# Third pass of a graph kernel: the order of two ScalarE steps in each group of edges

**Profiler page.** How to read it: one execution, slowest core, us unless ns; L and a number is a source line. 1 busy time by engine, 2 the same in 40 slices (tenths; PEclk the granted TensorE clock), 3 DMA queues, 4 the chain that set the end, 5 groups by cost and what they waited for, 6 DMA issues and landing times.

```text
span 8415.8 us, 220341 instructions
## 1 busy us (share of the span) xinstructions
PE 6049.0 (72%) x66486; PEld 5226.7 (62%) x66486; DVE 4514.3 (54%) x20344; ACT 3255.6 (39%) x9247; POOL 5895.8 (70%) x6108
## 2 busy tenths in 40 slices
PE   4999998888997666666666666666666656666665
PEld 4888887777886555555555555555555545556655
DVE  7777777777777333333333333333333357776677
ACT  3444444444445222222222222222222236665565
POOL 6777777777775777777777777777777755555554
PEclk7999999999998555555555555555555579898898
DMA  3222222222225444444444444444444466666665
GB/s 115 60 61 60 60 61 60 60 60 60 60 60 141 117 120 119 119 119 120 119 119 119 119 119 119 119 120 120 120 120 120 120 162 197 195 198 191 190 199 151
DMA packets 942732, 982.31 MB, mean 117 GB/s; under 512 B 295532, under 2 KB 789478, under 8 KB 942442
## 3 DMA queue, kind: packets, MB, share of 16 engines
q0 software_dynamic: 248592, 517.70, 23.6%
q1 hardware_dynamic: 353577, 294.08, 12.2%
q10 hardware_dynamic: 340530, 170.14, 7.4%
HBM read 782.42 MB, written 202.27 MB: 117 GB/s over the span
## 4 chain that ended last, share of the span: by engine, by line
POOL 48%; issue 25%; PE 11%; DVE 7%; ACT 6%; DMA 1%; DVEq 1%; POOLq 0%; ACTq 0%; SPq 0%
POOL arena L627 35%; POOL arena L639 12%; ACT arena L1107 5%; PE psum L935 4%; DVE arena L1592 2%; PE psum L805 2%; PE psum L755 2%; PE psum L923 1%; DMA arena<-in_x_dram,idx 1%; PE psum L741 1%; DVE arena L1249 1%; DVE arena L1323 1%; DVEq L1335 0%; ACT y_all L1040 0%; DVE acc L1155 0%
## 5 line engine op out<-in xcount | busy, mean ns | idle before, releaser
L627 POOL DMA_INDIRECT arena<-table,idx x4040 | 3849.1, 953 | 1717.4 <-issue 1127.9
L639 POOL DMA_INDIRECT arena<-in_x_dram,idx x1944 | 1888.3, 971 | 625.9 <-issue 604.4
L1005 ACT ACTIVATE arena<-psum 128x294 bf16<-128x294 f32 x2608 | 1086.9, 417 | 1323.4 <-PE psum L741 1190.5
L869 PE MATMUL psum<-ident,arena 128*40 128x128 f32 x3248 | 760.4, 415 | 1081.4 <-DVE arena L1249 1081.4
L1514 DVE TENSOR_TENSOR arena<-psum,arena 128x512 f32<-128x512 f32 x404 | 279.5, 692 | 2163.8 <-DMA arena<-table,idx 2151.8
L877 PE MATMUL psum<-arena 40*128 40x64 f32 x6464 | 1402.9, 408 | 0.2
L805 PE MATMUL psum<-arena,y_all 128*128 128x96 bf16 x15876 | 1390.8, 210 | 0.0
L877 PEld LDWEIGHTS psum<-arena 40*128 40x128 f32 x6464 | 1347.8, 317 | 43.9 <-ACT arena L1073 11.7
L805 PE MATMUL psum<-arena 128*128 128x96 bf16 x7938 | 1266.4, 211 | 0.0
L869 PEld LDWEIGHTS psum<-ident,arena 128*40 128x40 f32 x3248 | 437.5, 145 | 1281.5 <-issue 1129.7
L805 PEld LDWEIGHTS psum<-arena,y_all 128*128 128x128 bf16 x15876 | 1161.1, 101 | 38.0
(11 more groups left out here) (226 smaller groups left out, 8051.1 us busy)
## 6 DMA issues: line engine op xcount, KB each, us to landing
edge_rows<-arena ACTq DMA_DIRECT2D x404, 384.0 KB, 3.3
arena<-edge_rows SPq DMA_DIRECT2D x404, 384.0 KB
arena<-src_lo SPq DMA_DIRECT2D x406, 192.0 KB
arena<-table,idx POOLq DMA_INDIRECT x4040
arena<-in_x_dram,idx POOLq DMA_INDIRECT x1944
arena<-x_pad SPq DMA_DIRECT2D x162, 64.0 KB
x_part<-arena ACTq DMA_DIRECT2D x162, 64.0 KB
table<-arena SPq DMA_DIRECT2D x14, 672.0 KB, 4.9
```

Source lines behind the costliest of these rows:

```text
L627: pool.indirect_dma_start(out=place[:, s, u, :], out_offset=None, in_=table, in_offset=bass.IndirectOffsetOnAxis(idx[:, s, u:u + 1], 0)).t ...
L639: pool.indirect_dma_start(out=rows0[:, k % SLOTS0, u, :], out_offset=None, in_=x, in_offset=bass.IndirectOffsetOnAxis(idx0[:, q:q + 1], 0) ...
L869: last = nc.tensor.transpose(oh_psum(at % 2)[:, u * P:(u + 1) * P], onehot[:, at, u, :], ident[:, :])
L1005: nc.scalar.activation(cnt[:, half * HALF:(half + 1) * HALF, j * SPAN:(j + 1) * SPAN], psum[:, j % RING, 0:HALF * SPAN].rearrange("p (h d) ...
```

**Timings so far.**

| what | before |
|---|---|
| time, median of 3 (lowest, highest) | 8415.68 us (8413.22, 8416.91) |
| profiled execution: time, span | 8417.6 us, 8415.8 us |
| granted TensorE clock, mean of the span | 0.723 |
| busy share of the span: PE, DVE, ACT, POOL | 72%, 54%, 39%, 70% |
| third pass, 7300 to 7700 us: PE, DVE, ACT, POOL busy | 273.63, 282.00, 243.21, 209.91 us of 400 |
| mean of one instruction: scaling (L1107), sums copy (L1119), selection (L1592) | 316, 278, 314 ns |

**Task.**

```python
xt = x @ conv_w
msg = xt[row_f] * norm[:, None]        # norm = dinv[row] * edge_weight * dinv[col]
out = jax.ops.segment_sum(msg, col_f, num_segments=n)
return out + conv_b
```

**Modification.** In each group ScalarE now waits for the weights of the next group and scales that group's one-hots first, and then waits for this group's products and copies its sums. The instructions and their number stay the same.

```diff
                 for s in range(SLOTS):
                     copy_meta(b * (SLOTS * UNITS) + (s + AHEAD) * UNITS, s + AHEAD)
+                    scale(c * SLOTS + (s + 2), (s + 1) % SLOTS)
                     act.wait_ge(p2.used, c * SLOTS + (s + 1 + SLOTS))
                     act.wait_ge(s_turned, c * SLOTS + (s + 1))
                     nc.scalar.activation(sums_sb[:, s % 2, :], psum[0:TALL, s % 2, 0:C], ACT.Copy).then_inc(s_copied, 1)
-                    scale(c * SLOTS + (s + 2), (s + 1) % SLOTS)
```

**Outcome.** Change in run time: +1.4%.

The changed kernel takes 8528.33 us (8519.36 to 8533.73); the ratio to the kernel before is 1.0137, interval 1.0121 to 1.0153, so it is slower by about 114 us (the kernel before took 8414.45 us beside it), 1.13 us for each of the 101 rounds. Its profiled execution has a span of 8517.5 us, 101.7 us above that of before.

What follows compares the result with a forecast made beforehand. The prediction took a ring of waits between engines, plus each round's seam, as the bound. Seam +0.75 and last turn +0.4 give +1.15 us over 101 rounds, +116 us; with 15 us for the clock, 8545 us, range 8465 to 8640.

Steps and rivals of the forecast that it cites:

- the turn waits for the copy and the copy for the scaling: Third pass: TensorE runs the turn of group s before the products of s+1, so these wait for scaling and copy too.
- the seam grow by 0.75 us: Between rounds: copy and turn, which ran while VectorE selected weights, now follow the scaling, +0.75 us a round.
- the last turn of a round wait 0.4 us longer: End of each round: the last turn waits for one more scaling and copy, about +0.4 us.
- inside the round nothing is gained: Between groups of a round: a new ring over two groups takes 6.8 us, 3.4 a group, against 3.39 before.
- The ring: Inside a round: look-up, selection, scaling, copy, turn, products and next look-up form a loop of waits spanning two groups, 6.8 us.
- the 6.8 of the forecast: Inside a round: estimated time of the new ring over two groups, gaps included, 6.8 us.
- the sum of the order: Whole round: longer seam plus later last turn, +1.15 us in each of 101 rounds, +116 us.
- the order's cost in rounds at half speed: Rounds where TensorE runs at half speed: the new order costs an estimated +1.3 us each.
- 15 us for a clock that may fall further: TensorE at the seam: a longer idle stretch may lower its clock further, 15 us added in all.
- The other side: Inside rounds: weights ready early, scaling hidden wholly behind products, a round 1.5 us shorter, 8265 us; chance of faster 0.10.

**Why the forecast of the time held and several of its terms did not.**

The forecast was 8545 us; 8528 was measured. The outcome has two causes of about the same size. The first is the order: TensorE works in order, the turn of a group stands ahead of the next group's products, and the turn waits for a copy that ScalarE now makes only after the next scaling. That costs 0.51 us in each of 101 rounds at full clock. The second is the clock: TensorE then also idles in longer pieces, its clock falls oftener, and that costs another 0.56 us a round. With TensorE's idle stretches filled by extra small products in both kernels, so that both run at a granted clock of 1.00 in the stretch looked at, a round took 14.00 us in the old order and 14.51 in the new; without filler it took 15.00 and 16.07.

A round has four slots, 0 to 3, one for each group. Its seam is the stretch from the end of the turn of slot 3 to the products of slot 1.

- The forecast said that TensorE works in order, and that the turn waits for the copy and the copy for the scaling. Right. In the trace after, the chain goes scaling, copy, turn, products, and the products at the seam start 0.66 us after the scaling that they need, with a copy and a turn between; before they started 0.12 us after it. The Trainium skill, page "TensorE: Matmul & The Clock Gate", "Part 2: What happens when you issue a matmul", says that only weight loads are pulled ahead and that the matmuls themselves stay in program order; the trace agrees: the products of slot 1 start 0.36 us after the turn that waited (7788.92 to 7789.28).
- It let the seam grow by 0.75 us, 0.4 for the copy and 0.35 for the turn. Right in kind, too large: 5.01 to 5.55 us in a full-speed round, 0.54. Copy and turn take 0.30 and 0.36 there, and the 0.12 us from scaling to products that they replace was not taken off. With the new order in slot 0 alone, the slot of this copy and turn, the time from the products of slot 0 to those of slot 1 grew by 0.5 us like for like (4.83 to 5.32).
- It let the last turn of a round wait 0.4 us longer. That measured 0.43.
- It held that inside the round nothing is gained, 3.4 us a group as before. Wrong. Two groups took 6.32 us instead of 6.77. The ring was seen rightly (products, look-up, selection, scaling, copy, turn, products), but its terms add up to about 6.1 us, and the 6.8 of the forecast needs 0.7 us of gaps, where the trace leaves 0.2. With the new order in the two middle slots alone, a round at full speed lasted 13.65 us against 14.00, and the kernel took 8296 us, 1.4% less than before.
- So the sum of the order was put at +1.15 us a round (116 us), and it is +0.51 (52 us).
- It put the order's cost in rounds at half speed at +1.3 us. The traces do not show that: rounds with two products at half speed lasted 16.58 us before and 16.95 after, though not the same two products of the four. What made the mean dearer beyond the order is that fewer rounds run wholly at full speed, 5 of 36 after and 24 of 39 before.
- It added 15 us for a clock that may fall further. Right in direction, too small: about 0.56 us a round, some 57 us. The mean granted clock hides it (0.89 before, 0.87 after), for what counts is how often products on the path run at 1.94 us instead of 1.07. The misses of order and clock, one too large and one too small, nearly cancel; that the total came out is in part luck.
- The other side, scaling hidden behind products and 8265 us, did not come about: between 7400 and 8000 us the scaling waited 239.2 us for VectorE's weights, where it had waited 29.2 before. Where the new order was kept to the two middle slots, 8296 us was reached. Of the 1.28 us by which the mean round got shorter there (15.00 to 13.72), about 0.35 are the order and the rest a clock that stayed up (0.98 from 7300 to 7700 us, 0.89 before); why it stayed up is open.

**What to carry to other kernels.**

Before a step is moved ahead on one engine, look at what the step that it overtakes releases on the other engines: on an in-order engine a late turn of small size holds back everything queued behind it. Where slots of an unrolled loop have different waits, decide the order slot by slot: here the two middle slots won 0.45 us a round and the first and last lost 0.97. And a forecast for TensorE needs two sums, one at full clock and one for how the idle stretches shift.

**What was not expected of the hardware.**

Adding 24 small products to every round of the kernel before (1.26 us of TensorE in a stretch where it idled) made it 1.1% faster, ratio 0.9890 (0.9873 to 0.9906): the granted clock between 7300 and 7700 us went from 0.89 to 1.00, the level of 2.4 GHz throughout, and products of 1.94 us vanished there. The Trainium skill, page "TensorE: Matmul & The Clock Gate", "Part 1: The HAM clock gate", says that the throttled state is the default and activity releases it; the runs with filler agree. With the new order in slot 0 alone, which lengthens TensorE's idle piece at the seam to 3.00 us, the clock fell at the same place in every round of the stretch looked at, so that a seam longer by half a microsecond cost 2 us a round (15.00 to 17.07).
